# Gathering all bias and norm vectors as 64 rows and spreading them by TensorE products, with x turned on TensorE, in an 8-core conditioned residual kernel

## What was changed

- One row of 512 for each of four vectors of an id (layer 0 bias, b2, gamma, beta) and for layer 2's gamma and beta is gathered into 64 partitions: rows 0 to 31 for the high fp32r part, and the same rows again in 32 to 63 for the low part. A product with a column of ones in two places, repeated 128 times, spreads one vector over all partitions (`spread_ln`), or adds it to a product in PSUM (`add_row`, for the layer 0 bias and b2).
- The host no longer sends x turned, nor the repeated bias; TensorE turns x (`x_turn`) and ScalarE copies it out.
- The ids arrive on one partition, are cast, spread by a product with a row of ones, and VectorE makes the row numbers from PSUM.
- GpSimd's additions of the layer 0 bias and of b2 and its late gathers of full-width vectors are gone. The copies of layer 2's gamma and beta come from products, too.
- Some waits and the orders of loads, gathers, copies and products move; `x3`, `nb`, `sq` and the spread vectors get other buffers.

The diff, cut to its core:

```diff
+        vec_id, vec_sub, vec_row = (sb(n, [2 * LO, 1], i32) for n in ("vec_id", "vec_sub", "vec_row"))
+        vec_raw, vec_r = sb("vec_raw", [2 * LO, C]), sb("vec_r", [2 * LO, C], f32r)
+        pick_raw, pick_r = sb("pick_raw", [2 * LO, N_PICK]), sb("pick_r", [2 * LO, N_PICK], f32r)
...
+        def ln_part(b, part):
+            if b % 2 == 0:
+                return buf("soma1")[:, part * C:(part + 1) * C]
+            n = b - 1 + part
+            return buf("xT")[:, n * C:(n + 1) * C]
+        W0_AT = 2 * [w0_land[:, 0], w0_land[:, 1]]
+        W1_AT = 2 * [w1_land[:, 0], w1_land[:, 1]]
+        N_SPREAD = 2 * NB + 2
+        LAST_SPREAD = 2 * NB
+        LN_AFTER_L0 = {2: 0, 3: 1, 6: 2, 7: 3}
+        def spread_row(n):
+            return VECS * (n // 2) + 2 + n % 2 if n < LAST_SPREAD else VECS * NB + n - LAST_SPREAD
+        def spread_home(n):
+            return ln_part(n // 2, n % 2) if n < LAST_SPREAD else gamma_beta_t[:, (n - LAST_SPREAD) * C:(n - LAST_SPREAD + 1) * C]
...
-                sp.dma_start(ids_t[:, :, :].rearrange("p z b -> p (z b)"), ids.partition_broadcast(P)).then_inc(S["ids_loaded"], 16)
...
+                sp.dma_start(ids_row[:, :], ids.rearrange("(o n) -> o n", o=1)).then_inc(S["ids_loaded"], 16)
             def load_x(b):
                 sp.dma_start(xs[:, b], x[b:b + 1].rearrange("a t c -> (a t) c")).then_inc(S[f"x_loaded_{b}"], 16)
             def load_matrix(n):
-                if n == WG_X:
-                    sp.wait_ge(S["ln_lo_made"], LN_PARTS)
-                    sp.wait_ge(S["ln_picked"], 1)
+                if n == WG_CTX:
+                    sp.wait_ge(S["w0_loaded_0_0"], 16)
                 if n == SOMA:
                     sp.wait_ge(lo_made[WG_CTX], CC)
                 if n >= TEMP:
-                    b = NB - 2 + n - TEMP
-                    sp.wait_ge(S["l0_done"], 2 * (b + 1))
-                    sp.wait_ge(S["xb0_ready"], b + 1)
-                    sp.wait_ge(S["w1_loaded_1"], 16 * (NB // 2))
+                    sp.wait_ge(S["l0_done"], 2 * (n - TEMP + 3))
                 sp.dma_start(MATRICES[n][3], MATRICES[n][0].rearrange("(a p) c -> p a c", p=P)).then_inc(raw_loaded[n], 16)
...
-            load_row_ids()
             load_ids()
             load_x(0)
             load_x(1)
-            load_xT(0)
             load_matrix(WG_CTX)
-            load_xT(1)
-            load_xT(2)
+            load_matrix(WG_X)
+            load_x(2)
+            load_x(3)
             load_wn1()
-            load_x(3)
-            load_x(2)
-            load_xT(3)
-            load_matrix(WG_X)
             load_matrix(SOMA)
             load_matrix(TEMP)
-            load_gamma_beta()
             load_matrix(OUT)
...
+            def gather_vectors():
+                pool.wait_ge(S["vec_rows_made"], 1)
+                g_.indirect_dma_start(vec_raw[:, :], None, vec_rows,
+                                      bass.IndirectOffsetOnAxis(ap=vec_row[:, :], axis=0)).then_inc(S["vec_loaded"], 16)
             def gather_w0(b, half):
-                pool.wait_ge(S["rows_made"], 2)
                 if b >= 2:
                     pool.wait_ge(S["l0_done"], 2 * (b - 2) + half + 1)
-                    if half:
-                        pool.wait_ge(S["xb0_ready"], b - 1)
-                dst, table = ((w0_land[:, b % 2, 0:HALF], w0_rows_0), (w0_land[:, b % 2, HALF:2 * HALF + C], w0_rows_1))[half]
-                g_.indirect_dma_start(dst, None, table,
-                                      bass.IndirectOffsetOnAxis(ap=rows_t[:, 0, b:b + 1], axis=0)).then_inc(S[f"w0_loaded_{b % 2}_{half}"], 16)
+                else:
+                    pool.wait_ge(S["rows_made"], 1)
+                g_.indirect_dma_start(W0_AT[b][:, half * HALF:(half + 1) * HALF], None, (w0_rows_0, w0_rows_1)[half],
+                                      bass.IndirectOffsetOnAxis(ap=rows_t[:, b:b + 1], axis=0)).then_inc(S[f"w0_loaded_{b}_{half}"], 16)
             def gather_w1(b):
-                pool.wait_ge(S["rows_made"], 2)
                 if b >= 2:
-                    pool.wait_ge(S["l1_done"], b - 2 + 1)
-                g_.indirect_dma_start(w1_land[:, b % 2], None, w1_rows,
-                                      bass.IndirectOffsetOnAxis(ap=rows_t[:, 1, b:b + 1], axis=0)).then_inc(S[f"w1_loaded_{b % 2}"], 16)
...
+                    pool.wait_ge(S["l1_done"], b - 1)
                 else:
-                    pool.wait_ge(S["ln_loaded"], 16 * (b - N_SPREAD + 1))
+                    pool.wait_ge(S["rows_made"], 1)
+                g_.indirect_dma_start(W1_AT[b], None, w1_rows,
+                                      bass.IndirectOffsetOnAxis(ap=rows_t[:, NB + b:NB + b + 1], axis=0)).then_inc(S[f"w1_loaded_{b}"], 16)
...
+            def make_pick():
+                g_.memset(pick_raw[:, :], 0.0).then_inc(S["pick_step"], 1)
+                for n, off in enumerate((0, -LO)):
+                    pool.wait_ge(S["pick_step"], n + 1)
+                    g_.affine_select(out=pick_raw[:, :], in_=pick_raw[:, :], compare_op=ALU.not_equal, fill=1.0, base=off,
+                                     pattern=[[-1, N_PICK]], channel_multiplier=1).then_inc(S["pick_step"], 1)
...
-            def x_plus_b0(b):
-                pool.wait_ge(S[f"w0_loaded_{b % 2}_1"], 16 * (b // 2 + 1))
-                pool.wait_ge(S[f"x_loaded_{b}"], 16)
-                g_.tensor_tensor(xs[:, b], xs[:, b], w0_land[:, b % 2, CC * C:(CC + 1) * C], ALU.add).then_inc(S["xb0_ready"], 1)
-            def x1_plus_b2(b):
-                wait_ln(b, 0)
+            def x1_plus_beta(b):
+                pool.wait_ge(S["ln_made"], 2 * b + 2)
                 pool.wait_ge(S["x1_ready"], b + 1)
-                g_.tensor_tensor(ln_part(b, 0), ln_part(b, 0), xs[:, b], ALU.add).then_inc(S["xb2_ready"], 1)
-            def x1_plus_beta(b):
-                wait_ln(b, 2)
-                pool.wait_ge(S["x1_ready"], b + 1)
-                g_.tensor_tensor(ln_part(b, 2), ln_part(b, 2), xs[:, b], ALU.add).then_inc(S["xb_ready"], 1)
+                g_.tensor_tensor(ln_part(b, 1), ln_part(b, 1), xs[:, b], ALU.add).then_inc(S["xb_ready"], 1)
...
             make_row_numbers()
-            make_ln_pick()
-            gather_ln_rows()
             make_identity()
-            table_rows()
-            make_iotas()
             gather_w0(0, 0)
             gather_w0(0, 1)
+            gather_vectors()
+            gather_w1(0)
+            make_pick()
             gather_w0(1, 0)
-            gather_w1(0)
             gather_w0(1, 1)
+            make_iotas()
             gather_w1(1)
             gather_w0(2, 0)
-            x_plus_b0(0)
             gather_w0(2, 1)
-            x1_plus_b2(0)
+            gather_w1(2)
+            x1_plus_beta(0)
             gather_w0(3, 0)
-            x_plus_b0(1)
-            x1_plus_beta(0)
+            rstd1(0)
             gather_w0(3, 1)
-            x1_plus_b2(1)
-            rstd1(0)
             x1_plus_beta(1)
-            gather_w1(2)
-            x_plus_b0(2)
+            gather_w1(3)
             rstd1(1)
-            gather_ln(2)
-            gather_w1(3)
-            x_plus_b0(3)
             x1_plus_beta(2)
-            x1_plus_b2(2)
+            mask_spread()
             rstd1(2)
             state_weights(0)
-            gather_ln(3)
-            mask_spread()
+            x1_plus_beta(3)
             lo_part(TEMP, 0)
             lo_part(TEMP, 1)
-            x1_plus_b2(3)
-            x1_plus_beta(3)
             add_terms(0, 2)
...
+            def pick_copy():
+                act.wait_ge(S["pick_step"], 3)
+                a_.activation(pick_r[:, :], pick_raw[:, :], ACT.Copy).then_inc(S["pick_made"], 1)
+            def vector_hi():
+                act.wait_ge(S["vec_loaded"], 16)
+                a_.activation(vec_r[:, :], vec_raw[:, :], ACT.Copy).then_inc(S["vec_hi"], 1)
+            def copy_ln(n):
                 act.wait_ge(S["ln_spread"], n + 1)
-                a_.activation(ln_part(b, part), HALVES[n % 2][:, :], ACT.Copy).then_inc(S["ln_made"], 1)
+                if n in LN_AFTER_L0:
+                    act.wait_ge(S["l0_done"], 2 * LN_AFTER_L0[n] + 2)
+                if n == 4:
+                    act.wait_ge(S["x2_ready"], 1)
+                a_.activation(spread_home(n), ln_bank(n)[:, :], ACT.Copy).then_inc(S["ln_made"], 1)
+            def x_turned(b):
+                act.wait_ge(S["x_turned"], b + 1)
+                a_.activation(xT[:, b], TURNS[b % 2][:, :].rearrange("p (a t) -> p a t", a=CC), ACT.Copy).then_inc(S["xT_ready"], 1)
...
-            pick_ln()
+            load_vector_ids()
             load_consts()
-            ln_hi(0)
-            ln_hi(1)
-            ln_hi(2)
+            x_turned(0)
             logs()
-            copy_ln(0, 0)
+            pick_copy()
+            vector_hi()
             exps()
-            copy_ln(0, 1)
+            x_turned(1)
+            copy_ln(0)
+            copy_ln(1)
+            x1_turned(0)
+            copy_ln(2)
```

(172 more changed lines are left out.)

94 lines of the change are left out of this document (21 added, 73 removed).

## The program it belongs to

```python
# L0: a table of 8 matrices, picked by itok_B_0_7
x = x + (einsum('bnh,boh->bno', x, weight[id0]) + bias[id0][:, None, :])
# L1: a table of 10 adapters, picked by itok_B_0_8
h = relu(einsum('bsh,bha->bsa', x, W1[id1]) + b1[id1][:, None, :])
y = x + einsum('bsa,bah->bsh', h, W2[id1]) + b2[id1][:, None, :]
x = x + (y - mean(y)) * rsqrt(var(y) + eps) * gamma[id1][:, None, :] + beta[id1][:, None, :]
# L2: gates (Wg, Wsoma, Wtemp), 32 exponential moving averages over the tokens,
#     an output product Wout, then a layer norm with one gamma and beta for all batches
x = x + L2(x)
# L3: x + zX*lap_x(x) + zY*lap_y(x) + zR*x*(1-x), over the 128x512 grid
x = x + L3(x)
```

## Where the time went without the edit

| what | value |
|---|---|
| time, median of 3 runs | 168.5 us (167.98 to 175.58) |
| profiled execution, span of its slowest core (core 7) | 165.9 us (cores: 161.3 to 165.9); its own device time is not listed apart |
| busy over the span | PE 136.2 us (82%), DVE 119.7 (72%), POOL 93.8 (57%), ACT 64.3 (39%) |
| DMA | 18.35 MB, 7438 packets |
| chain that ended last, by engine | PE 35%, DVE 26%, POOL 18%, issue 11%, DMA 6%, ACT 2% |

### Its profile

The page is one execution under the profiler, slowest core; times in us unless marked ns, Lnnn a source line. Parts: engine busy times, 40 slices in busy tenths (PEclk is TensorE's granted clock), DMA queues, the critical chain, the costliest instruction groups (busy, mean ns, idle before and its releaser), DMA issues.

```text
span 165.9 us, 2303 instructions; the slowest of 8 cores (161.3 to 165.9 us)
## 1 busy us (share of the span) xinstructions
PE 136.2 (82%) x796; PEld 104.3 (63%) x796; DVE 119.7 (72%) x211; ACT 64.3 (39%) x129; POOL 93.8 (57%) x117
## 2 busy tenths in 40 slices
PE   0934699769999968799699999999998998998470
PEld 0832346146459757789599878689886566966210
DVE  0007919996699999976953679196875898996783
ACT  4009465546451781350844431352240512361020
POOL 6375057946774505398999975085884300670390
PEclk9995589975899999999999999999999999999965
DMA  0899988997339789050000000000000000002003
GB/s 4 261 227 349 324 264 267 288 330 302 139 26 267 280 237 380 19 190 0 4 0 0 0 4 0 0 0 4 2 0 0 0 0 0 4 0 91 35 0 126
DMA packets 7438, 18.35 MB, mean 111 GB/s; under 512 B 866, under 2 KB 1378, under 8 KB 7428
## 3 DMA queue, kind: packets, MB, share of 16 engines
q1 hardware_dynamic: 5188, 9.18, 17.5%
q0 software_dynamic: 2048, 8.93, 17.0%
q10 hardware_dynamic: 192, 0.11, 0.3%
HBM read 17.17 MB, written 1.05 MB: 110 GB/s over the span
## 4 chain that ended last, share of the span: by engine, by line
PE 35%; DVE 26%; POOL 18%; issue 11%; DMA 6%; ACT 2%; DVEq 0%; POOLq 0%
PE bank L1283 8%; PE bank L1297 6%; PE bank L1430 6%; POOL work L459 6%; DMA w_land<-in_w_rows,rows_t 6%; PE bank L1466 4%; PE bank L1276 3%; DVE vj L947 3%; PE bank L1444 3%; DVE wg_r L861 2%; POOL wtemp_r L431 2%; DVE work L1039 2%; POOL w_land L326 2%; DVE work L1078 2%; POOL ln_land L400 2%
## 5 line engine op out<-in xcount | busy, mean ns | idle before, releaser
L1283 PE MATMUL bank<-x2h,wg_r 128*128 128x256 f32 x192 | 24.6, 284 | 3.4 <-DVE bank L994 1.9
L1283 PEld LDWEIGHTS bank<-x2h,wg_r 128*128 128x128 f32 x192 | 23.4, 188 | 4.8 <-DVE bank L994 2.0
L459 POOL TENSOR_TENSOR work<-work 128x448 f32<-128x448 f32 (+6 forms) x28 | 22.8, 814 | 3.6 <-DVE work L1039 1.5
L1297 PE MATMUL bank<-w_land,work 128*128 128x512 f32 x32 | 18.4, 723 | 2.3 <-DMA w_land<-in_w_rows,rows_t 2.3
L1039 DVE TENSOR_TENSOR work<-bank,work 128x512 f32<-128x512 f32 (+7 forms) x32 | 13.2, 450 | 7.7 <-POOL work L459 4.8
L411 POOL TENSOR_TENSOR work<-work,scal 128x1 f32<-128x1 f32 x8 | 2.5, 311 | 28.5 <-DVE work L1082 17.8
L1430 PE MATMUL bank<-gh,amath 128*128 128x512 f32 x48 | 13.3, 409 | 1.0 <-DVE work L1039 1.0
L326 POOL DMA_INDIRECT w_land<-in_w_rows,rows_t x8 | 8.2, 1030 | 9.3 <-PE bank L1297 7.1
L1050 DVE TENSOR_TENSOR w_land<-bank,blend_n 128x512 f32<-128x512 f32 x16 | 10.9, 689 | 3.4 <-PE bank L1430 3.4
L1297 PEld LDWEIGHTS bank<-w_land,work 128*128 128x128 f32 x32 | 7.0, 234 | 10.0 <-issue 10.0
L1466 PE MATMUL bank<-wout_r,x2h 128*128 128x512 f32 x48 | 12.2, 400 | 0.8 <-DVE work L1104 0.8
(11 more groups left out here) (172 smaller groups left out, 295.6 us busy)
## 6 DMA issues: line engine op xcount, KB each, us to landing
work<-in_L_cond_Wg SPq DMA_DIRECT2D x2, 1024.0 KB, 12.8
work<-in_x SPq DMA_DIRECT2D x4, 256.0 KB, 8.0
work<-in_xT SPq DMA_DIRECT2D x4, 256.0 KB, 8.0
work<-in_L_cond_Wsoma SPq DMA_DIRECT2D x1, 1024.0 KB, 8.7
w_land<-in_L_cond_Wtemp SPq DMA_DIRECT2D x1, 1024.0 KB, 7.2
w_land<-in_L_cond_Wout SPq DMA_DIRECT2D x1, 1024.0 KB, 9.9
gamma_beta_t<-in_gamma_beta SPq DMA_DIRECT2D x1, 512.0 KB, 8.1
out<-work SPq DMA_DIRECT2D x2, 256.0 KB, 2.1
```

The source lines that it names most:

```text
L459: g_.tensor_tensor(dst, dst, src, ALU.add).then_inc(S["acc_ready"], 1)
L1283: ins = mm(dst, weight[:, w_part, first_block + a, o * P:(o + 1) * P], act[:, x_part, a], start=(not onto and a + w_part + x_part == 0), s ...
L1297: ins = mm(ROWS[b % 2][:, :], xT[:, b % 2, a], w0_land[:, b % 2, a * C:(a + 1) * C], start=(a == 0), stop=(a == CC - 1))
```

## Forecast, written ahead of the run

VectorE's order was taken as the bound, with the split of gathered vectors after its exponent work the new limit at the start. Minus 5, perhaps minus 2, plus 2 to 3: about minus 4.5, 164.0 us (158.0 to 169.5, 8 in 10).

## On the chip

The kernel now needs 11.6% more time.

The kernel got slower: 186.47 us (median of 5 runs, 186.06 to 186.79) against 168.5 us. The ratio to the kernel before is 1.1163, with a 95% interval of 1.1092 to 1.1235. Some executions of any kernel are several per cent slower than the rest (the kernel before took 166.5 to 177.2 us on one chip), so every ratio here is of the fast executions alone and differs a little from the quotient of the medians.

The account below looks back on a forecast made before the run.

Parts of the forecast that it names:

- A serial start shortened to a first x1 row: Front of the kernel: first gather at about 3 us, landing near 9; first x1 row at about 20 against 24.90.
- The minus 5 us: Gain from the earlier first x1 row, minus 5 us, kept only as far as VectorE's own order of work lets it.
- Four copies ahead of the second x2 split: On ScalarE, four spread-vector copies ahead of that split wait for the last layer 0 product: plus 2 to 3 us.
- Less of GpSimd on a full VectorE: Where VectorE is full, less interference from GpSimd gives perhaps 2 us more gain.
- The strongest way to the other side: Copies and gathers stall full VectorE 6 to 9 us instead of 3, about 172.5 us; slower by over 2%: 0.12.

## Afterwards

### Why the prediction was wrong

The forecast was about 164 us, faster; measured were 186.47 us, a ratio of 1.1163.

**The main cause** is the order of the engines' lists, ScalarE's above all. In the changed kernel the copies of spread vectors and the ReLUs stand ahead of the high parts of the first weight matrix and of the moving-average vectors, while VectorE's list, left as it was, still wants the low parts made from them first. VectorE waited 8.29 and 4.93 us there. It waited 4.25 us more where four copies stand ahead of the second x2 copy, since their spread products stand behind the last layer 0 product in TensorE's list. With only these two places of the order mended (the early one in ScalarE's list, the late one in ScalarE's and TensorE's), and all products of the change kept, the ratio fell from 1.1163 to 1.0395: 7.7 of 11.6 points, 5.0 for the early place alone and 3.1 for the late one alone (give or take 1.9 and 0.9, by the intervals). With GpSimd's first two low parts of the fourth weight matrix held back as well it was 1.0150.

Step by step:

- *A serial start shortened to a first x1 row (the end of layer 0 of batch 0) at about 20 us.* Right for the slowest core: 20.42 against 24.90, with the first gather at 3.47 and the first product at 8.85. On the other cores the row had come at 21.10 to 24.18 before, so they gained less.
- *The minus 5 us that this gives is kept, as far as VectorE's own order lets it.* Wrong, and the step that failed. At the second x1 row nothing was left of it (34.78 against 33.88), at the first y row (the end of layer 1's products for batch 0) the kernel was 4.8 us behind (41.79 against 36.97). The forecast looked at VectorE's order and at how full VectorE was, and did not lay the new list of ScalarE beside it. With the early stretch of ScalarE's list put back in an order that suits VectorE, the first y row came at 35.03. That such an order alone costs time was shown the other way round, too: the kernel before, with ReLUs and copies ahead of the high parts in ScalarE's list and nothing else changed, had a ratio of 1.0223 (1.0148 to 1.0299).
- *Four copies ahead of the second x2 split cost 2 to 3 us.* The mechanism was right, the size too small: with the copies and their products moved behind the split and the first gate product the ratio fell by 3.1 points, 5.2 us at 168.5. The gate product then started 4.1 us earlier and took 3.13 instead of 5.49 us.
- *Less of GpSimd on a full VectorE gives 2 us.* Right early, wrong sign late. Three groups of VectorE operations that had run beside GpSimd additions before 37 us took 2.40, 2.63 and 1.66 us in the kernel before and 0.69, 1.29 and 0.69 us in the changed one, but VectorE then waited for ScalarE, and the time did not fall by it. Later GpSimd, freed of eight additions and two gathers, came early with its low parts. In the kernel with both orders mended they ran beside VectorE's split of the modulation and its own low part (1.53 and 1.78 us, against 0.41 and 0.68 before). Holding them back lowered the ratio by 2.4 points, 4.1 us at 168.5, though only the second of the two operations became short again; TensorE's wait for VectorE there fell from 1.53 to 0.40 us. The Trainium skill, "GPSIMD Engine Reference", section "8. Key points", says that GpSimd shares its SBUF interfaces with VectorE and that they contend when a VectorE instruction has two SBUF inputs. The trace agrees for the low part, which has two: 1.78 us beside GpSimd, 0.68 without.
- *The strongest way to the other side, copies and gathers that stall VectorE for 6 to 9 us, about 172.5 us.* It named the engine and the kind of loss, but only the late place. Its own terms (minus 5, minus 2, plus 6 to 9) come to 167.5 to 170.5 us, not 172.5. In the changed kernel the gathers did not show: the last layer 0 products followed at 54.11 without idle time ahead of them. With ScalarE's early order mended one of them did: GpSimd stood 11.32 us in front of the gather that waits for layer 1 of batch 0, and VectorE waited 2.22 us for the addition behind it.
- *TensorE's clock was not in the sum.* It should have been: after idle times of 4.23 and 1.90 us TensorE ran at a granted clock of 0.50, 1.2 GHz, and four layer 0 products took 3.75 us, the first gate product 5.49. The first is hardly a loss against the slowest core of the kernel before, where the same four took 3.62 us; the second is, against 3.11. With the idle times filled by products that nobody reads they took 1.96 and 3.14 us, and the ratio fell by 2.8 points. This share is not in addition to the order: with both places of the order mended and no filling they took 1.95 and 3.13 us.

ScalarE did what its list had next and nothing else: the high part that ran at 32.01 ran at 24.51 when it stood ahead of the waiting copy. The Trainium skill, "PSUM — Partial Sum Buffer", section "Engine vs sequencer instructions", calls the queues of ScalarE, VectorE and GpSimd strict FIFO; the trace agrees, with 6.78 us of ScalarE idle in front of that copy.

What stays open: the last 1.5% (1.1 to 1.9) of the kernel with both orders mended and the low parts held back. On the slowest cores its first modulation product still starts 1.6 us ahead of the kernel before (68.71 against 70.35). The first gate product of the second pair of batches ends 1.2 us behind (87.56 against 86.38): TensorE idled 2.34 instead of 1.57 us shortly ahead of it, and it took 4.34 instead of 3.09 us. So the traces put the rest there; no run mended that place. TensorE is busy 143.1 us in that kernel against 136.2 before, by the added products and by slow stretches such as this one; how much is the products' was not tried.

### What to carry to other kernels

When work moves to another engine, lay the lists of all engines side by side: an operation that waits (here a copy whose new home had to come free) holds everything behind it in its engine's list, and an unchanged list on another engine may want just that first. An engine with spare time (ScalarE was busy 36%) can still set the end by its order. An engine that gets less work arrives earlier, so ask what it then runs beside.

### What was unexpected of the hardware

Products that nobody reads, put into 4 us and 2 us of TensorE's idle time, made the changed kernel faster: a ratio of 1.0882 instead of 1.1163, by a granted clock of 1.00 instead of 0.50 in the products behind them. Twenty such products ahead of the first bias product (which adds layer 0's bias) hardly changed the layer 0 products 6 us later (3.59 against 3.78 us).

A VectorE subtraction of 128 by 256 took 0.41 us while GpSimd was idle (in the kernel before) and 1.51 us beside one GpSimd addition (in the kernel with all three places mended), over three times as long.
